# A new order of work inside each step of a fused attention and feed-forward layer

## The chip, the core and the metric

The kernel runs on one core of a Trainium2 chip. The engines named here are PE (TensorE, matmuls and transposes), DVE (VectorE), ACT (ScalarE), POOL (GpSimd) and SP (which starts DMAs). Each runs its own list of instructions in the order written; semaphores hold an instruction back until another engine has got far enough. The metric is the device time of one execution in microseconds (us); lower is better.

## The reference, cut to what matters

Two transformer layers on 4 batches of 1024 tokens with 512 features. The change is inside the first:

```
xn = layernorm(x)
# differential attention, 8 heads: two score maps per head, causal
a1, a2 = softmax(q1 @ k1.T / 8), softmax(q2 @ k2.T / 8)
out    = (a1 - lambda * a2) @ v
out    = out * rsqrt(mean(out**2 over groups of 8) + eps) * (1 - L_INIT)
attn   = out @ wo.T
# feed-forward on the same xn
ffn    = fwht(silu(xn @ W1.T) * (xn @ W3.T)) @ W2.T
x      = x + attn + ffn
```

The second layer (a gated recurrence and 64 routed experts) follows it in time and is not touched.

## The kernel before, in words

`layer0` holds the first layer. For each of 4 batches it makes 64 steps i = 0..63; step i handles head i // 8 and query tile j = i % 8 (128 queries against (j + 1) * 128 keys). Between batches lie 13 slots in which the last work of one batch and the normalization, transposes and values of the next run side by side; after the last batch come 10 slots of last work. Every engine walks the same generator `phases()`, and within a step its work stands in the order of the source: that order is all that sets it. There is no scheduler.

All matmuls of the products are done three times (high times high, low times high, high times low part of fp32 numbers, `three_products`, L59 to L61), so every result that is multiplied again is first split: ACT copies the high part, DVE subtracts it for the low part (`turn_high` L720 and `turn_low` L539 for transposed maps; `proj_high` L734/L736 and `proj_low` L559/L562 for queries and keys), and for weights and the hidden layer POOL makes the low part (L706, L702).

In a step PE does, in this order:

- every second step, the values product of two query tiles of the maps (`values`, L893, into `pv_ps`), which needs the transposed maps `attT`
- the turned part: up to four 128x128 transposes of the combined map of step i - 2 (`turn_map`, L825, into `turn_ps`)
- the gate (even i) or up product (odd i) of the feed-forward: 12 matmuls into `product_ps` (names `w_gate`, `w_up`)
- every second step, the fold (L941), which adds the two halves of the values product after ACT has copied them to `outT` (L765)
- in pair steps, one transpose of `heads_out` (two heads side by side; the pair), into the same `turn_ps`
- the scores (L912, with the causal mask L915)
- a second turned part where the map has over four tiles (i % 8 in 6, 7, 0, 1)
- the down product of the feed-forward: 6 matmuls (`w_down`)
- on even steps up to i = 54, a projection of the next head's queries or keys: 12 matmuls (`w_qk`)
- in pair steps, the output product: 3 matmuls (`w_out`)

Pair steps are i = 16 to 23, 32 to 39, 48 to 55 and the first 8 slots after step 63. `turn_ps` is one bank: a transpose into it waits until DVE has read what was there before. `product_ps` has two banks, which all gate, up, down, projection and output products take in turn (the numbers `gb`), and a product waits until DVE has emptied the bank of the product two before it (`open_bank`, semaphore `z_gb_free`).

The softmax of a step goes through three engines: DVE takes the row maxima of the scores (L660), ACT the exponentials with their sums (L799), DVE the reciprocal of the sums (L591) and from it one factor per row, `comb` (L596); POOL then scales the second map by `comb` (L685) and adds the first (L690). The result is transposed by PE one step later. POOL also raises the mean squares of the pair to the power -0.5 (L694), which DVE's norm of `heads_out` (L609) waits for. POOL's order in step i is: scale and add of step i - 1, power for pair step i + 1, low part of the hidden layer (odd i), low parts of the weights loaded in this step.

`add_y` (L552) adds a down or output product to the layer sum on DVE. The projection, `heads_out` (L643: values product times reciprocal) and the mean square with its epsilon (L630) are DVE's as well.

## Time and profile before

| | |
|---|---|
| device time, median of 3 runs | 3775.64 us (3774.65 to 3775.76) |
| profiled execution | 3770.78 us, its span 3769.0 us |
| first layer's steps and slots, one batch to the next | about 622 us, four times |
| PE busy | 3183.8 us, 84% of the span |
| DVE, POOL, ACT busy | 1951.8, 1859.7, 1364.2 us |
| granted TensorE clock, mean | 0.94 of full speed |

The profile is one execution, taken on the chip. An engine's busy share is no measure of what it costs: in the first layer PE is the engine that is nearly always busy, and what matters there is where it stands idle and for whom. In a timeline a matmul of 512 columns is drawn 0.39 us long, but the next one starts 0.23 us after it at full clock; the drawn end overlaps the next start.

### The profile page before, as it was taken

How to read it: one execution, taken by the hardware profiler on the slowest of the kernel's cores; microseconds unless marked ns; L12 is line 12 of the kernel's file. 1: busy time of each engine (PE TensorE's matmuls, PEld its weight loads, DVE VectorE, ACT ScalarE, POOL GpSimd, SP SyncE). 2: the span in 40 equal slices, each digit the busy share in tenths (PEclk: the TensorE clock that was granted, in tenths of full speed). 3: DMA queues.
4: the chain of work that ended last, by engine and by line, in shares of the span. 5: the costliest groups of instructions: out<-in, count | busy, mean ns of one | idle time of the engine just before them, and what ended most of it. 6: DMA issues, size and time to landing. Idle time of an engine off the chain costs nothing. (4 is left out here: it accounts for less than half of the span.)

```text
span 3769.0 us, 46728 instructions
## 1 busy us (share of the span) xinstructions
PE 3183.8 (84%) x16049; PEld 2443.1 (65%) x16049; DVE 1951.8 (52%) x3951; ACT 1364.2 (36%) x2989; POOL 1859.7 (49%) x1707
## 2 busy tenths in 40 slices
PE   2899999899999979999989999995888983088776
PEld 0677777677777767777767777773776762044443
DVE  6355556645565655655664556565544655811110
ACT  2344444344444424444443444443323321022221
POOL 3256667646576645765773657654222241033333
PEclk9899999999999999999999999997998986589998
DMA  5211111321111141110123111103121111099897
GB/s 156 83 37 43 40 37 43 106 71 45 31 43 45 40 134 40 40 48 29 40 84 98 43 37 40 42 21 121 54 70 67 58 64 60 18 266 246 240 245 177
DMA packets 251183, 301.99 MB, mean 80 GB/s; under 512 B 19664, under 2 KB 168016, under 8 KB 250320
## 3 DMA queue, kind: packets, MB, share of 16 engines
q1 hardware_dynamic: 236624, 263.49, 22.3%
q0 software_dynamic: 14336, 35.66, 4.5%
q8 instruction: 123, 2.02, 0.2%
q14 instruction: 100, 0.82, 0.1%
HBM read 233.46 MB, written 65.57 MB: 79 GB/s over the span
## 5 line engine op out<-in xcount | busy, mean ns | idle before, releaser
L799 ACT ACTIVATE probs<-score_ps,neg_max 128x640 f32<-128x640 f32 (+7 forms) x512 | 374.4, 738 | 363.0 <-DVE neg_max L660 362.5
L690 POOL TENSOR_TENSOR probs<-probs 128x512 f32<-128x512 f32 (+3 forms) x384 | 383.4, 1013 | 10.7
L685 POOL TENSOR_SCALAR probs<-probs,comb 128x512 f32<-128x512 f32 (+3 forms) x384 | 230.0, 607 | 309.2 <-DVE comb L596 301.3
L660 DVE TENSOR_REDUCE neg_max<-score_ps 128x2 f32<-128x256 f32 (+7 forms) x256 | 346.5, 1353 | 58.9 <-PE score_ps L915 55.2
L694 POOL TENSOR_TENSOR out_root<-out_root,neg_half 128x16 f32<-128x16 f32 x128 | 371.8, 2907 | 5.7 <-DVE out_root L630 5.7
L552 DVE TENSOR_TENSOR layer_sum<-product_ps,layer_sum 128x512 f32<-128x512 f32 x384 | 262.4, 684 | 44.7 <-PE product_ps L61 41.6
L912 PE MATMUL score_ps<-keys_all,queries_all 64*128 64x512 f32 (+3 forms) x2304 | 277.2, 363 | 0.0
L539 DVE TENSOR_TENSOR attT<-turn_ps,attT 128x512 fp32r<-128x512 f32 (+3 forms) x384 | 211.6, 551 | 84.5 <-ACT attT L720 84.3
L720 ACT ACTIVATE attT<-turn_ps 128x512 fp32r<-128x512 f32 (+3 forms) x384 | 188.2, 490 | 142.8 <-PE turn_ps L825 142.8
L912 PEld LDWEIGHTS score_ps<-keys_all,queries_all 64*128 64x128 f32 x2304 | 187.8, 185 | 74.0 <-issue 44.7
L59 PE MATMUL product_ps<-xT_hi,w_up 128*128 128x512 f32 x512 | 211.6, 413 | 28.3 <-DVE queries_all L559 20.2
L1676 POOL DMA_INDIRECT out_dram<-e_y,slots x64 | 101.5, 1586 | 263.6 <-DMA out_dram<-e_y,slots 222.4
L59 PE MATMUL product_ps<-w_down,hidden_split 128*128 128x512 f32 x512 | 227.2, 444 | 0.0
L825 PE MATMUL turn_ps<-ident_sb,probs 128*128 128x128 f32 x1152 | 196.3, 280 | 26.4 <-DVE pairT L539 21.4
L59 PE MATMUL product_ps<-xT_hi,w_gate 128*128 128x512 f32 x512 | 211.8, 414 | 0.0
L61 PE MATMUL product_ps<-w_down,hidden_split 128*128 128x512 f32 x512 | 205.3, 401 | 0.0
L60 PE MATMUL product_ps<-w_down,hidden_split 128*128 128x512 f32 x512 | 203.7, 398 | 0.0
L893 PEld LDWEIGHTS pv_ps<-attT,values 128*128 128x128 f32 x1280 | 166.3, 190 | 56.1 <-DVE attT L539 49.8
L59 PE MATMUL product_ps<-xT_hi,w_qk 128*128 128x512 f32 x512 | 201.2, 393 | 0.0
L61 PE MATMUL product_ps<-xT_hi,w_gate 128*128 128x512 f32 x512 | 200.9, 392 | 0.0
L61 PE MATMUL product_ps<-xT_hi,w_up 128*128 128x512 f32 x512 | 200.9, 392 | 0.0
L60 PE MATMUL product_ps<-xT_lo,w_up 128*128 128x512 f32 x512 | 200.3, 391 | 0.0
(248 smaller groups left out, 7676.3 us busy)
## 6 DMA issues: line engine op xcount, KB each, us to landing
e_gate_up<-in_w_gate_dram SPq DMA_DIRECT2D x64, 384.0 KB, 4.0
e_gate_up<-in_w_up_dram SPq DMA_DIRECT2D x64, 384.0 KB, 5.4
e_down<-in_w_down_dram SPq DMA_DIRECT2D x64, 384.0 KB, 6.8
w_stage<-in_wqk_dram SPq DMA_DIRECT2D x64, 256.0 KB, 3.1
w_stage<-in_w1T_dram SPq DMA_DIRECT2D x64, 256.0 KB, 2.6
w_stage<-in_w3T_dram SPq DMA_DIRECT2D x64, 256.0 KB, 2.7
values_by_head<-hidden_split SPq DMA_DIRECT2D x32, 512.0 KB, 3.2
w_stage<-w_transformed SPq DMA_DIRECT2D x64, 256.0 KB, 2.7
```

Of the source, the lines that this page charges most:

```text
L59: pe.matmul(out, w[0], x[0], start=first, stop=False)
L60: pe.matmul(out, w[0], x[1], start=False, stop=False)
L61: return pe.matmul(out, w[1], x[0], start=False, stop=last)
L539: dve.tensor_tensor(out, TT[:, 0:w].rearrange("p (k n) -> p k n", n=P), hi.bitcast(F32), ALU.subtract)\
L552: dve.tensor_tensor(Y[:, t, :], gbank(*key), Y[:, t, :], ALU.add).then_inc(s_gbfree, 1)
L660: dve.tensor_reduce(nmax[:, i % 2, :], score_tile(i % NT), AX.X, ALU.max, negate=True)\
L685: pool.tensor_scalar(PR[:, r, 1, c], PR[:, r, 1, c], comb[:, i % 4:i % 4 + 1], 1.0, ALU.mult, ALU.mult)\
L690: pool.tensor_tensor(PR[:, r, 0, c], PR[:, r, 0, c], PR[:, r, 1, c], ALU.add).then_inc(s_comb, 1)
L694: pool.tensor_tensor(grp[:, t % 4, :], grp[:, t % 4, :], neg_half[:, :], ALU.pow).then_inc(s_oroot, 1)
L799: act.activation(PR[:, i % 2, q, 0:(j + 1) * P], score_tile(j)[:, q, :], ACT.Exp, bias=nmax[:, i % 2, q:q + 1], accum_out=sums[:, i % 16, ...
L825: ins = pe.transpose(TT[:, q * P:(q + 1) * P], v, ident[:, :])
L912: pe.matmul(score_bank(q, j, c0)[:, 0:w], Q[rows, r, qp, j * P:(j + 1) * P], K[rows, r, kp, c0:c0 + w], start=(m == 0), stop=(m == 2 and c ...
```

## The change

Within a step the same instructions are issued in another order. Nothing is added or taken away, on any engine, and POOL's and SP's programs are the same. In a step PE now does: gate or up product, values, turned part, down product, fold, transpose of the pair, scores, second turned part, output product, projection. The banks of `product_ps` are numbered in the new order, so in pair steps the output product comes before the projection. ACT's tanh of the gate product goes ahead of its copy `outT` and of its part of the turned map, its copy of the hidden layer ahead of that of the pair. On DVE:

- adding the output product of the step before comes first, ahead of the projection's low part
- `heads_out` of a group moves from the end of its step to the start of the next
- the gate or up product's multiplication comes ahead of the first turned map
- the reciprocal comes behind the first turned map, the mean square behind it, then the adding of the down product, then `comb`
- then the pair's low part and the row maxima, as before

```diff
@@ gb: the banks in turn @@
                 if has_down(i):
                     gb["D", b, i] = len(gb)
+                if pair_at(i):
+                    gb["W", b, i] = len(gb)
                 if proj_at(i):
                     gb[("P", b) + proj_at(i)] = len(gb)
-                if pair_at(i):
-                    gb["W", b, i] = len(gb)
...
@@ vector @@
+                        if pair_at(i - 1):
+                            add_y(("W", b, i - 1), pair_at(i - 1)[1])
                         if proj_at(i - 1):
                             proj_low(b, *proj_at(i - 1))
-                        if 1 <= i <= STEPS:
-                            r = (i - 1) % 16
-                            dve.wait_ge(s_exp, 2 * (b * STEPS + i))
-                            dve.reciprocal(rsum[:, r, :], sums[:, r, :]).then_inc(s_rs, 1)
-                        if pair_at(i - 1):
-                            add_y(("W", b, i - 1), pair_at(i - 1)[1])
-                        if 1 <= i <= STEPS:
-                            dve.wait_ge(s_rs, b * STEPS + i)
-                            dve.scalar_tensor_tensor(comb[:, i % 4:i % 4 + 1], sums[:, r, 0:1], lam_s[:, 3:4],
-                                                     rsum[:, r, 1:2], ALU.mult, ALU.mult).then_inc(s_cc, 1)
+                        g = group_at(i - 1) if i else None
...
-                        if has_turn(i):
-                            map_low(b, i, 0)
                         if i < STEPS:
                             n, u = gb["GU", b, i], i // 2
...
+                        if has_turn(i):
+                            map_low(b, i, 0)
+                        if 1 <= i <= STEPS:
+                            r = (i - 1) % 16
+                            dve.wait_ge(s_exp, 2 * (b * STEPS + i))
+                            dve.reciprocal(rsum[:, r, :], sums[:, r, :]).then_inc(s_rs, 1)
...
+                        if has_down(i):
+                            p, t4 = divmod(i - 5, 4)
...
+                            add_y(("D", b, i), t)
+                        if 1 <= i <= STEPS:
+                            r = (i - 1) % 16
+                            dve.wait_ge(s_rs, b * STEPS + i)
+                            dve.scalar_tensor_tensor(comb[:, i % 4:i % 4 + 1], sums[:, r, 0:1], lam_s[:, 3:4],
+                                                     rsum[:, r, 1:2], ALU.mult, ALU.mult).then_inc(s_cc, 1)
                         if pair_at(i):
                             turn_low(b, i, 2, OTP[:, 1:2, :], OTP[:, 0:1, :])
...
@@ scalar @@
+                        if i < STEPS and i % 2 == 0:
+                            act.wait_ge(s_gbf, gb["GU", b, i] + 1)
+                            act.activation(sg[:, :], gbank("GU", b, i), ACT.Tanh, scale=0.5).then_inc(s_tanh, 1)
                         g = group_at(i)
...
@@ tensor @@
                     if b is not None:
+                        if i < STEPS:
+                            gate_up(b, i)
                         g = group_at(i)
                         if g is not None:
                             values(b, g)
...
                     if b is not None:
-                        if i < STEPS:
-                            gate_up(b, i)
+                        if has_down(i):
+                            down(b, i)
                         if g is not None:
                             pe.wait_ge(s_ot, b * GROUPS + g + 1)
...
-                        if has_down(i):
-                            down(b, i)
...
+                        if pair_at(i):
+                            output(b, i)
                         if proj_at(i):
                             project(b, *proj_at(i))
-                        if pair_at(i):
-                            output(b, i)
```

PE from the mask of step 15's scores (L915) before the change, over the second turned part and the down product (`w_down`) to the values product of step 16 and its gate product (`w_gate`):

```order
L915 MATMUL score_ps<-maskb,identb 128x128 x2
L825 MATMUL turn_ps<-ident_sb,probs 128x128 x2
L59 MATMUL product_ps<-w_down,hidden_split 128x512
L60 MATMUL product_ps<-w_down,hidden_split 128x512
L61 MATMUL product_ps<-w_down,hidden_split 128x512
L59 MATMUL product_ps<-w_down,hidden_split 128x512
L60 MATMUL product_ps<-w_down,hidden_split 128x512
L61 MATMUL product_ps<-w_down,hidden_split 128x512
L893 MATMUL pv_ps<-attT,values 128x256 x10
L893 MATMUL pv_ps<-attT,values 128x128 x2
L825 MATMUL turn_ps<-ident_sb,probs 128x128 x4
L59 MATMUL product_ps<-xT_hi,w_gate 128x512
```

The same place after the change:

```order
L916 MATMUL score_ps<-maskb,identb 128x128 x2
L826 MATMUL turn_ps<-ident_sb,probs 128x128 x2
L59 MATMUL product_ps<-xT_hi,w_gate 128x512
L60 MATMUL product_ps<-xT_lo,w_gate 128x512
L61 MATMUL product_ps<-xT_hi,w_gate 128x512
```

The down product no longer stands between the scores of step 15 and the values product; the gate product of step 16 does, and the values product follows its twelve matmuls.

PE in step 16, a pair step, before the change, from the end of its gate product over the fold (`outT`), the transpose of the pair (`heads_out`) and the scores to the down product:

```order
L60 MATMUL product_ps<-xT_lo,w_gate 128x512
L61 MATMUL product_ps<-xT_hi,w_gate 128x512
L941 MATMUL pv_ps<-fold,outT 128x64 x2
L825 MATMUL turn_ps<-ident_sb,heads_out 128x128
L912 MATMUL score_ps<-keys_all,queries_all 128x128 x6
L915 MATMUL score_ps<-maskb,identb 128x128 x2
L825 MATMUL turn_ps<-ident_sb,probs 128x128 x3
L59 MATMUL product_ps<-w_down,hidden_split 128x512
```

After the change, from the end of its down product to the output product (`w_out`):

```order
L59 MATMUL product_ps<-w_down,hidden_split 128x512
L60 MATMUL product_ps<-w_down,hidden_split 128x512
L61 MATMUL product_ps<-w_down,hidden_split 128x512
L944 MATMUL pv_ps<-fold,outT 128x64 x2
L826 MATMUL turn_ps<-ident_sb,heads_out 128x128
L913 MATMUL score_ps<-keys_all,queries_all 128x128 x6
L916 MATMUL score_ps<-maskb,identb 128x128 x2
L826 MATMUL turn_ps<-ident_sb,probs 128x128 x3
L59 MATMUL product_ps<-w_out,pairT 128x512
L60 MATMUL product_ps<-w_out,pairT 128x512
```

The transpose of the pair now follows the first turned part after 6 matmuls and the fold, not after 12 and the fold, and the output product follows the second turned part directly.

DVE from the reciprocal of step 15's sums to the end of step 16's maps before the change (L609 is the norm that waits for POOL's power, L539 with `attT` the first turned map, L620 the gate, L630 the mean square):

```order
L591 RECIPROCAL sum_recip<-exp_sums 128x2
L596 SCALAR_TENSOR_TENSOR comb<-exp_sums,lam_sum,sum_recip 128x1
L602 TENSOR_REDUCE out_root<-out_squares 128x16
L609 SCALAR_TENSOR_TENSOR heads_out<-heads_out,out_root 128x128
L539 TENSOR_TENSOR attT<-turn_ps,attT 128x4x128
L620 SCALAR_TENSOR_TENSOR hidden<-gate_tanh,product_ps 128x512
L630 TENSOR_SCALAR out_root<-out_root 128x16
L643 TENSOR_SCALAR heads_out<-pv_ps,sum_recip 128x64 x2
L539 TENSOR_TENSOR pairT<-turn_ps,pairT 128x128
L660 TENSOR_REDUCE neg_max<-score_ps 128x2
L539 TENSOR_TENSOR attT<-turn_ps,attT 128x3x128
```

DVE from the end of step 15 after the change (L615 is now the norm, L624 the gate, L640 the mean square, L661 `comb`, L667 the maxima):

```order
L539 TENSOR_TENSOR attT<-turn_ps,attT 128x2x128
L608 TENSOR_REDUCE out_root<-out_squares 128x16
L615 SCALAR_TENSOR_TENSOR heads_out<-heads_out,out_root 128x128
L624 SCALAR_TENSOR_TENSOR hidden<-gate_tanh,product_ps 128x512
L539 TENSOR_TENSOR attT<-turn_ps,attT 128x4x128
L636 RECIPROCAL sum_recip<-exp_sums 128x2
L640 TENSOR_SCALAR out_root<-out_root 128x16
L552 TENSOR_TENSOR layer_sum<-product_ps,layer_sum 128x512
L661 SCALAR_TENSOR_TENSOR comb<-exp_sums,lam_sum,sum_recip 128x1
L539 TENSOR_TENSOR pairT<-turn_ps,pairT 128x128
L667 TENSOR_REDUCE neg_max<-score_ps 128x2
L539 TENSOR_TENSOR attT<-turn_ps,attT 128x3x128
```

The norm and the gate now stand ahead of the first turned map, and reciprocal, mean square, the sum of the down product and `comb` stand between it and the pair's low part, which stood right behind the gate and `heads_out`.

## Rows read from the trace of the kernel before

**Rows 1.** Busy time by engine in steps 16 to 23: us, engines, granted clock, DMA.
```profile
1515.00:1590.00 75.00, 70.18 (x391) 56.43 (x393) 45.24 (x100) 33.56 (x82) 60.21 (x47) 1.00 0.15 43
```

**Rows 2.** PE's waits in the first layer: us in total, times, longest.
```profile
PE pv_ps L893 <- DVE attT L539: 28.4, 32, 1.2
PE product_ps L59 <- DVE queries_all L559: 20.2, 24, 1.1
PE turn_ps L825 <- DVE pairT L539: 19.7, 30, 1.0
PE turn_ps L825 <- DVE attT L539: 13.8, 10, 2.4
PE product_ps L59 <- DVE keys_all L562: 8.1, 24, 0.4
```

**Rows 3.** Timeline of PE: start, length drawn, what; idle before it in brackets.
```profile
1505.68 0.29 PE L915 MATMUL score_ps<-maskb,identb 128*128 128x128 bf16 x2
...
1507.31 0.39 PE L59 MATMUL product_ps<-xT_hi,w_qk 128*128 128x512 f32 x1
...
1510.40 0.48 PE L59 MATMUL product_ps<-xT_hi,w_up 128*128 128x512 f32 x1
...
1514.93 0.29 PE L915 MATMUL score_ps<-maskb,identb 128*128 128x128 bf16 x2
...
1518.05 1.63 PE L893 MATMUL pv_ps<-attT,values 128*128 128x256 f32 x12 [1.22 <-DVE attT L539]
...
1522.75 0.55 PE L941 MATMUL pv_ps<-fold,outT 128*128 128x64 f32 x4
...
1553.80 0.29 PE L915 MATMUL score_ps<-maskb,identb 128*128 128x128 bf16 x2
...
1559.95 0.28 PE L825 MATMUL turn_ps<-ident_sb,heads_out 128*128 128x128 f32 x1
```

**Rows 4.** Timeline of DVE in steps 14 to 18.
```profile
1506.71 2.01 DVE L660 TENSOR_REDUCE neg_max<-score_ps 128x2 f32<-128x1792 f32 x1
...
1512.60 0.69 DVE L559 SCALAR_TENSOR_TENSOR queries_all<-product_ps,queries_all 128x512 fp32r<-128x512 f32 x1 [3.08 <-ACT queries_all L734]
...
1515.39 2.28 DVE L660 TENSOR_REDUCE neg_max<-score_ps 128x2 f32<-128x2048 f32 x1
...
1539.56 1.26 DVE L609 SCALAR_TENSOR_TENSOR heads_out<-heads_out,out_root 128x128 f32<-128x128 f32 x1
```

**Rows 5.** Timeline of ACT in step 16.
```profile
1521.14 0.37 ACT L765 ACTIVATE outT<-pv_ps 128x256 f32<-128x256 f32 x1
...
1522.94 0.60 ACT L776 ACTIVATE gate_tanh<-product_ps 128x512 f32<-128x512 f32 x1 [0.94 <-PE product_ps L61]
```

**Rows 6.** Timeline of POOL in steps 15 to 21.
```profile
1514.10 1.25 POOL L685 TENSOR_SCALAR probs<-probs,comb 128x512 f32<-128x512 f32 x2
...
1517.55 2.91 POOL L694 TENSOR_TENSOR out_root<-out_root,neg_half 128x16 f32<-128x16 f32 x1
1520.42 1.29 POOL L702 TENSOR_TENSOR hidden_split<-hidden,hidden_split 128x512 fp32r<-128x512 f32 x1
...
1539.38 1.29 POOL L706 TENSOR_TENSOR w_down<-w_stage,w_down 128x512 fp32r<-128x512 f32 x1
...
1550.63 0.75 POOL L685 TENSOR_SCALAR probs<-probs,comb 128x384 f32<-128x384 f32 x1 [1.84 <-DVE comb L596]
...
1552.44 2.91 POOL L694 TENSOR_TENSOR out_root<-out_root,neg_half 128x16 f32<-128x16 f32 x1
...
1568.04 1.21 POOL L685 TENSOR_SCALAR probs<-probs,comb 128x512 f32<-128x512 f32 x2 [5.09 <-DVE comb L596]
...
1570.88 2.90 POOL L694 TENSOR_TENSOR out_root<-out_root,neg_half 128x16 f32<-128x16 f32 x1
```

**Rows 7.** Busy time by engine in two stretches between batches, columns as in rows 1.
```profile
1321.00:1324.00 3.00, 0.97 (x6) 0.80 (x7) 2.18 (x6) 0.39 (x2) 3.00 (x5) 1.00 0.31 90
1324.00:1327.00 3.00, 3.00 (x9) 2.33 (x8) 1.25 (x2) 0.57 (x2) 3.00 (x3) 0.50 0.91 265
```

More of the change, by code:

```diff
@@ L585, in _ @@
                     if b is not None:
+                        if pair_at(i - 1):
+                            add_y(("W", b, i - 1), pair_at(i - 1)[1])
                         if proj_at(i - 1):
                             proj_low(b, *proj_at(i - 1))
[L588 to L597 removed]
+                        g = group_at(i - 1) if i else None
+                        if g is not None:
+                            h = g // 4
+                            dve.wait_ge(s_ox, b * GROUPS + g + 1)
+                            if h % 2 == 0:
+                                at = (b, 16 * (h // 2) + g % 4 * 2 + 1, 2) if h else (b - 1, STEPS + g % 4 * 2 + 1, 2)
+                                if at[0] >= 0:
+                                    dve.wait_ge(s_ttf, tt[at] + 1)
+                            for q in range(2):
+                                tile = 2 * (g % 4) + q
+                                r = (h * NT + tile) % 16
+                                ins = dve.tensor_scalar(O[:, tile, h % 2 * DH:(h % 2 + 1) * DH],
+                                                        PV[:, 2 * P + q * DH:2 * P + (q + 1) * DH], rsum[:, r, 0:1], None, ALU.mult)
+                            ins.then_inc(s_oxf, 1)
                         if pair_at(i + 2):
@@ L631, in _ @@
                                .then_inc(s_ms, 1)
-                        g = group_at(i)
-                        if g is not None:
-                            h = g // 4
-                            dve.wait_ge(s_ox, b * GROUPS + g + 1)
-                            if h % 2 == 0:
-                                at = (b, 16 * (h // 2) + g % 4 * 2 + 1, 2) if h else (b - 1, STEPS + g % 4 * 2 + 1, 2)
-                                if at[0] >= 0:
-                                    dve.wait_ge(s_ttf, tt[at] + 1)
-                            for q in range(2):
-                                tile = 2 * (g % 4) + q
-                                r = (h * NT + tile) % 16
-                                ins = dve.tensor_scalar(O[:, tile, h % 2 * DH:(h % 2 + 1) * DH],
-                                                        PV[:, 2 * P + q * DH:2 * P + (q + 1) * DH], rsum[:, r, 0:1], None, ALU.mult)
-                            ins.then_inc(s_oxf, 1)
                     if hb is not None and 2 <= s < 2 + NT:
@@ L773, in _ @@
                     if b is not None:
-                        if i < STEPS and i % 2 == 0:
-                            act.wait_ge(s_gbf, gb["GU", b, i] + 1)
-                            act.activation(sg[:, :], gbank("GU", b, i), ACT.Tanh, scale=0.5).then_inc(s_tanh, 1)
-                        if pair_at(i):
-                            at = (b, i - 1) if i % 16 else (b, i - 9) if i > 16 else (b - 1, STEPS + 7)
-                            if ("W",) + at in gb:
-                                act.wait_ge(s_gbf, gb[("W",) + at] + 1)
-                            turn_high(b, i, 2, OTP[:, 0:1, :])
                         if i < STEPS and i % 2:
@@ L790, in _ @@
                             act.activation(hidden_slot(u)[:, 0, :], hf[:, u % 2, :], ACT.Copy).then_inc(s_hh, 1)
+                        if pair_at(i):
+                            at = (b, i - 1) if i % 16 else (b, i - 9) if i > 16 else (b - 1, STEPS + 7)
+                            if ("W",) + at in gb:
+                                act.wait_ge(s_gbf, gb[("W",) + at] + 1)
+                            turn_high(b, i, 2, OTP[:, 0:1, :])
                         if has_second(i):
```

11 lines of the change are left out of this document (4 added, 7 removed).

## The prediction

> **What bounds the kernel now.** I read the busy shares of the first layer first, then PE's waits there, then the timelines of steps 14 to 23 of one batch, engine by engine. In steps 16 to 23 PE works 70.18 of 75 us at a granted clock of 1.00, its 2.4 GHz level, and POOL, next, 60.21 [rows 1]. So there a microsecond that PE waits is a microsecond of the result, and nothing else can be won, since the change takes no instruction away. The reader is to see in the list of waits how little that is: 28.4 us before the values product, 20.2 + 8.1 before the up product, 19.7 and 13.8 before transposes, over all four batches [rows 2]. The rest of the question is which new waits the order makes.
>
> **What goes.** The values product waits 32 times (after steps 7, 15, 23 and so on) for the low part of the second turned map, which DVE does after the long row maxima. Idle time is counted from a matmul's drawn end, and the next was due 0.16 before that (0.39 drawn; from start to start 0.23, as 1507.31 to 1510.40 holds twelve and four turns of 0.09 [rows 3]), so PE loses 28.4 + 32 x 0.16 = 33 us. Now the gate product stands between: 12 x 0.23 = 2.8 us. After step 15 the values product starts 3.12 us after the mask matmuls [rows 3]; in the new order it is due after mask and two turns (0.26) plus 2.8, which is 3.1. The wait goes. The up product waits 48 times, in pair steps, for the bank of a projection that ACT and DVE must split first; here turns stand before it, drawn too long by some 0.24, an estimate, so 28.3 + 48 x 0.24 = 40 us. Now two products before it comes the output product, which DVE adds first thing: this goes too. Of the ten waits of a turned map for a turned map four, in step 62, go with the gate's new place, an estimate of 5 us. Together 78 us, 2.1%.
>
> **What comes instead.** All times in this part count from the end of the scores (the mask's start plus 0.12) of the step named.
>
> 1. The down product of an odd step now follows the projection by two places instead of the up product doing so, and waits for the same bank. From the scores of step 14, PE is there after projection and turns, 3.09 us (1507.31 to 1510.40), plus 2.8 of the up product: 5.95. DVE starts the maxima 0.17 after the scores (before, 0.74 later than that, behind other work), and from there to the end of the queries' low part it took 1506.71 to 1513.29, 6.58 us [rows 3, 4]: 6.75. Wait 0.8 in steps 15, 31 and 47, 0.6 in step 7 (no square on ACT); after narrower scores none. 4 x (3 x 0.8 + 0.6) = 12 us.
>
> 2. Step 16 (and 32, 48), from the scores of step 15. PE is at the fold after 0.14 of turns, 4.70 for gate, values and turned part (1518.05 to 1522.75, in the other order) and 1.47 for six matmuls of the down product at 0.245: 6.3. ACT came to `outT` 5.75 after the maxima began (1515.39 to 1521.14), and the tanh of 0.60 now goes ahead [rows 4, 5]: `outT` ends near 6.8, the fold waits 0.5. Then the transpose of the pair needs `turn_ps`, that is DVE's first turned map, behind the gate, behind the norm, behind POOL's power. `comb` of step 14 used to come right after its exponentials; now it comes behind the sum of step 15's down product, some 0.3 us before zero. POOL took 1514.10 to 1520.46 from the scaling to the end of the power, 6.36 us, so the power ends at 6.2. At that moment POOL goes straight on with the hidden layer's low part (1520.42), 1.29 us [rows 6], and a norm that meets such an instruction is held to its end: the one at 1539.56 took 1.26 us beside the weight's low part of 1539.38, and both end within 0.15 of each other [rows 4, 6]. So the norm ends at 7.6, and the gate and the map, 0.69 each (what DVE takes for 128 x 512, as for the queries), at 8.9, where the transpose was due at 7.2: 1.6. After it DVE still has mean square (held by the weights' low parts, to 6.2 + 3 x 1.29 = 10.1), sum 0.69 and `comb` 0.2 before the pair's low part, 0.28: 11.2. The second turned part is due at 9.7, so it waits 1.5 where up to 1.1 was lost before: 0.4 more. 0.5 + 1.6 + 0.4 = 2.5, twelve times: 30 us.
>
> 3. Step 17, still from the scores of step 15: `comb` at 10.9, POOL's 6.36 and some, power at 17.6, one weight's low part ahead of the norm to 18.9, then the norm's own 0.3, gate and map 1.3: 20.4. PE is due at 11.2 + 0.9 (turns, output product) + 2.7 + 2.8 + 0.4 + 1.5 = 19.5. 0.9 x 12 = 11 us.
>
> 4. Steps 20, 22, 23. PE comes from the scores of step 19 to the transpose of the pair in 6.03 us with no wait (1553.92 to 1559.95, the same blocks in another order) [rows 3]. POOL took 1550.63 to 1555.35, 4.72, from scaling to power; with `comb` 0.15 before zero the power ends at 4.6, the hidden layer's low part at 5.9, norm, gate and a map of three tiles at 7.0: wait 0.9. In step 22 POOL's part is 1568.04 to 1573.78, 5.74 [rows 6], and `comb` comes 0.5 before zero: 5.3, 6.6, then 8.0 against some 6.7 of PE, which has four more matmuls of the values and a turn than in step 20: 1.2. In step 23 weights' low parts hold the norm instead: about 1.0. 3.1 x 12 = 37 us.
>
> Sum of the new waits 12 + 30 + 11 + 37 = 90 us; net 90 - 78 = +12 us. The slots between batches I put at nothing: the down product moves from behind the transpose to before the fold, and POOL's powers pace these slots either way. If that cover is gone, one down product of 1.5 us is bare in each of four: 6 us. The number no row shows in its new place is how long the norm and the mean square stand behind POOL: between nothing (they get in first) and a whole 1.29 us. I take the whole, by the row at 1539.56. The lower end takes 0.8 and about 0.4 off step 16, all off 17 and 20, 1.1 and 0.3 off 22 and 23, twelve times each: together 53 us. The upper end is that each of the new waits is half as long again, as these chains have no slack put in for starts: +45.
>
> The profiled execution took 3770.8 us, of which the span is 3769.0; 3770.8 + 12 = 3782.8. The median of the runs is 4.9 above the profiled one, so the forecast is 3787 us, 0.3% slower.
>
> **Rivals.** A: POOL's chain does not land on PE. The norm gets in before POOL's next instruction, or the powers come earlier than I have them because the steps before are longer. For it: POOL is idle a fifth of the time [rows 1]. Against: power and next instruction stand back to back [rows 6]. Then the new waits are 90 - 53 = 37, net -41: 3735 us. This is the other side, and it decides at one point, whether the norm in steps 16, 20 and 22 ends later than 6.5, 5.0 and 5.5 us after the scores.
>
> B: the clock falls in steps 16 and 17. Between batches, after 3 us in which PE worked 0.97, the next 3 us ran at 0.50, the 1.2 GHz level [rows 7]; the waits of step 16 are as long (0.5, 1.6 and 1.5 within some 5 us), though with more work between. Some 2.5 us lost each time, an estimate from 5 us of matmuls at half the clock, twelve times: +30, 3817 us. The Trainium skill ("TensorE: Matmul & The Clock Gate", Part 1) says that the array's clock is held down unless its recent work releases it; the trace agrees with its 0.50. By that rule the time would be this rival's; by the 1.00 of rows 1, over steps that hold waits of up to 1.2 us already, it is the forecast's. The clock rows decide.
>
> C: the change does not do what it is for: the exponentials' chain paces the steps, and waits only change their names. Then the time stays, 3776 us. Against it: PE's idle is under a tenth.
>
> **How the numbers follow.** Forecast 0.53, with its own range 3765 to 3810; A 0.27; B 0.14; C 0.06. 0.2% is 7.5 us, about what a measurement can tell from no change. Faster: 0.25 of A and 0.05 of the forecast, 0.30. Within: 0.17 of the forecast, C, and 0.02 of A, 0.25. Slower: 0.31 of the forecast and B, 0.45. The range reaches into A and B: 3738 to 3822 us.
>
> **What would show it.** In PE's waits the rows for the values product and for the up product in pair steps nearly vanish (under 8 us together, of 56.7). In their place stand a down product that waits for the queries' or keys' low part (about 10 us), a fold that waits for `outT` in steps 16, 32 and 48, and above all transposes of `heads_out` that wait for a turned map or the norm, some 50 us; `comb` no longer takes over 1 us in any number, and the norm does. I am wrong if the norm follows the power at once in steps 16 to 22, if the transposes of the pair do not wait, or if the granted clock in steps 16 to 23 is under 1.00.

## The result, and the profile after

The changed kernel takes 3798.2 us (median of 9 runs, 3783.8 to 3811.5) against 3773.5 us of the kernel before in the same sessions: ratio 1.0074, with an interval of 1.0058 to 1.009. It is 0.7% slower, a loss of 24.7 us between the medians. The forecast was 3787 us, a loss of 12, and the range 3738 to 3822.

The profiled execution has a span of 3794.2 us, 25.2 more than before. All of it lies in the first layer: from the mask matmuls of the first step to those of the last (256 steps and three sets of slots) it takes 2420.5 us (161.59 to 2582.08) where it took 2393.65 (160.74 to 2554.38), 26.8 more. This stretch is called the steps' time below.

What PE waits for in the first layer now (us in total, times, longest), to be held against [rows 2]:

```profile
PE turn_ps L826 <- DVE attT L539: 49.1, 55, 1.8
...
PE turn_ps L826 <- DVE pairT L539: 22.8, 20, 1.7
PE pv_ps L894 <- DVE attT L539: 11.6, 5, 2.9
PE product_ps L59 <- DVE queries_all L559: 9.8, 16, 0.7
PE product_ps L59 <- DVE pairT L539: 8.0, 10, 0.9
PE pv_ps L944 <- ACT outT L769: 6.9, 16, 0.5
```

The values product waited 32 times and now 5 times, only in the slots between batches and after the last. The up product's two rows are gone: the 16 waits for the queries are those of the down product. In their place stands the first row: transposes that wait for a turned map on DVE, 49.1 us now and 13.8 before (16.4 with the slots after the last batch, which the rows here take in).

The stretch that decides is step 16 (and 32 and 48, which look alike). PE's timeline of the changed kernel (start, length drawn, what; idle before it and what ended it), from step 15 to the projection of step 16, against [rows 3]:

```profile
1529.26 0.50 PE L59 MATMUL product_ps<-w_down,hidden_split 128*128 128x512 f32 x1 [0.66 <-DVE queries_all L559]
...
1532.43 0.29 PE L916 MATMUL score_ps<-maskb,identb 128*128 128x128 bf16 x2
...
1539.44 0.66 PE L944 MATMUL pv_ps<-fold,outT 128*128 128x64 f32 x4 [0.50 <-ACT outT L769]
1541.04 0.30 PE L826 MATMUL turn_ps<-ident_sb,heads_out 128*128 128x128 f32 x1 [0.94 <-DVE attT L539]
...
1543.15 0.52 PE L826 MATMUL turn_ps<-ident_sb,probs 128*128 128x128 f32 x3 [1.12 <-DVE pairT L539]
1543.42 0.47 PE L59 MATMUL product_ps<-w_out,pairT 128*128 128x512 f32 x1
...
1545.29 0.63 PE L61 MATMUL product_ps<-xT_hi,w_qk 128*128 128x512 f32 x1
...
1548.52 0.39 PE L59 MATMUL product_ps<-xT_hi,w_up 128*128 128x512 f32 x1
...
1579.32 0.30 PE L826 MATMUL turn_ps<-ident_sb,heads_out 128*128 128x128 f32 x1 [0.77 <-DVE attT L539]
...
1598.35 0.30 PE L826 MATMUL turn_ps<-ident_sb,heads_out 128*128 128x128 f32 x1 [0.80 <-DVE attT L539]
```

Three waits, 0.50, 0.94 and 1.12 us, stand within some four microseconds. Behind them the matmuls of the projection are drawn 0.63 long instead of 0.39. The windows there (us, then busy time of PE, PEld, DVE, ACT, POOL, granted clock, DMA share, GB/s), with columns as in [rows 1, 7], say why:

```profile
1538.00:1541.00 3.00, 1.59 (x9) 0.93 (x7) 2.35 (x6) 1.87 (x5) 3.00 (x4) 1.00 0.00 0
1541.00:1544.00 3.00, 1.85 (x14) 1.43 (x15) 2.33 (x5) 0.57 (x2) 2.15 (x3) 0.98 0.46 127
1544.00:1547.00 3.00, 3.00 (x9) 2.30 (x7) 1.15 (x2) 1.61 (x7) 3.00 (x4) 0.50 0.13 48
1547.00:1550.00 3.00, 3.00 (x14) 2.51 (x13) 0.65 (x2) 0.60 (x1) 3.00 (x2) 0.95 0.00 0
```

PE worked 1.59 and 1.85 of 3 us, and then the granted clock is 0.50, the 1.2 GHz level. The same happens behind each of the twelve steps 16, 32 and 48; before, the clock was 1.00 throughout these steps [rows 1].

What held PE up is on DVE and POOL. DVE in step 16, then two norms in steps 20 and 22, against [rows 4]:

```profile
1538.86 0.83 DVE L615 SCALAR_TENSOR_TENSOR heads_out<-heads_out,out_root 128x128 f32<-128x128 f32 x1
...
1540.21 0.68 DVE L539 TENSOR_TENSOR attT<-turn_ps,attT 128x512 fp32r<-128x512 f32 x1
...
1540.88 1.20 DVE L640 TENSOR_SCALAR out_root<-out_root 128x16 f32<-128x16 f32 x1
1542.00 0.68 DVE L552 TENSOR_TENSOR layer_sum<-product_ps,layer_sum 128x512 f32<-128x512 f32 x1
...
1542.72 0.28 DVE L539 TENSOR_TENSOR pairT<-turn_ps,pairT 128x128 fp32r<-128x128 f32 x1
...
1576.72 1.38 DVE L615 SCALAR_TENSOR_TENSOR heads_out<-heads_out,out_root 128x128 f32<-128x128 f32 x1 [1.04 <-POOL out_root L695]
...
1595.62 1.38 DVE L615 SCALAR_TENSOR_TENSOR heads_out<-heads_out,out_root 128x128 f32<-128x128 f32 x1 [2.27 <-POOL out_root L695]
```

POOL in the same places, against [rows 6]:

```profile
1535.38 2.91 POOL L695 TENSOR_TENSOR out_root<-out_root,neg_half 128x16 f32<-128x16 f32 x1
1538.26 1.28 POOL L703 TENSOR_TENSOR hidden_split<-hidden,hidden_split 128x512 fp32r<-128x512 f32 x1
1539.50 1.32 POOL L707 TENSOR_TENSOR w_gate<-w_stage,w_gate 128x512 fp32r<-128x512 f32 x1
1540.78 1.27 POOL L707 TENSOR_TENSOR w_out<-w_stage,w_out 128x512 fp32r<-128x512 f32 x1
...
1576.66 1.30 POOL L703 TENSOR_TENSOR hidden_split<-hidden,hidden_split 128x512 fp32r<-128x512 f32 x1
```

The power ends at 1538.29, POOL goes straight on, and the norm that starts at 1538.86 ends only at 1539.69, next to the end of the hidden layer's low part (1539.54). The mean square at 1540.88, 0.15 us where nothing is beside it, ends with the low part of `w_out`, and keeps the down product's sum and the pair's low part waiting. In steps 20 and 22 DVE waits for the power, and the norm then takes 1.38 us. Over the first layer the norm (count, busy us, mean ns) went from the first row to the second:

```profile
L609 DVE SCALAR_TENSOR_TENSOR heads_out<-heads_out,out_root 128x128 f32<-128x128 f32 x120 | 49.6, 413 | 1.4 <-POOL out_root L694 1.4
```

```profile
L615 DVE SCALAR_TENSOR_TENSOR heads_out<-heads_out,out_root 128x128 f32<-128x128 f32 x126 | 91.1, 723 | 56.5 <-POOL out_root L695 56.5
```

### The profile page after: what moved, and what is told of

It reads as the page before. It is cut to its first block and busy times, and to the rows that moved or that the text cites. A ratio compares the mean times of both kernels' runs of the same rounds, so it can differ in the third digit from the quotient of the medians.

```text
span 3794.2 us, 46728 instructions
## 1 busy us (share of the span) xinstructions
PE 3209.5 (85%) x16049; PEld 2464.1 (65%) x16049; DVE 1919.8 (51%) x3951; ACT 1363.9 (36%) x2989; POOL 1850.1 (49%) x1707
## 5 line engine op out<-in xcount | busy, mean ns | idle before, releaser
L686 POOL TENSOR_SCALAR probs<-probs,comb 128x512 f32<-128x512 f32 (+3 forms) x384 | 222.1, 587 | 662.1 <-DVE comb L661 660.9
L667 DVE TENSOR_REDUCE neg_max<-score_ps 128x2 f32<-128x256 f32 (+7 forms) x256 | 347.2, 1356 | 114.7 <-PE score_ps L916 112.7
L539 DVE TENSOR_TENSOR attT<-turn_ps,attT 128x512 fp32r<-128x512 f32 (+3 forms) x384 | 212.8, 554 | 104.2 <-ACT attT L721 100.7
L59 PE MATMUL product_ps<-xT_hi,w_qk 128*128 128x512 f32 x512 | 212.4, 415 | 0.2
L61 PE MATMUL product_ps<-xT_hi,w_qk 128*128 128x512 f32 x512 | 205.5, 401 | 0.0
L60 PE MATMUL product_ps<-xT_lo,w_qk 128*128 128x512 f32 x512 | 205.3, 401 | 0.0
L59 PE MATMUL product_ps<-xT_hi,w_up 128*128 128x512 f32 x512 | 200.8, 392 | 0.0
L61 PE MATMUL product_ps<-xT_hi,w_up 128*128 128x512 f32 x512 | 200.0, 391 | 0.0
```

The costliest lines, as they stand in the source:

```text
L59: pe.matmul(out, w[0], x[0], start=first, stop=False)
L60: pe.matmul(out, w[0], x[1], start=False, stop=False)
L61: return pe.matmul(out, w[1], x[0], start=False, stop=last)
L539: dve.tensor_tensor(out, TT[:, 0:w].rearrange("p (k n) -> p k n", n=P), hi.bitcast(F32), ALU.subtract)\
L667: dve.tensor_reduce(nmax[:, i % 2, :], score_tile(i % NT), AX.X, ALU.max, negate=True)\
L686: pool.tensor_scalar(PR[:, r, 1, c], PR[:, r, 1, c], comb[:, i % 4:i % 4 + 1], 1.0, ALU.mult, ALU.mult)\
```

## The experiments

Theory: the late factors (reciprocal and `comb`) push POOL's power, and with it norm, turned map and transpose of the pair, onto PE's path, and the waits so made in step 16 bring the clock down behind it; gate product first, down product between and output product ahead of the projection each help. Rivals: the loss behind step 16 has nothing to do with the clock; the factors pace nothing; one of the other three parts does the harm. Each run changes a few lines, and the table gives the ratio of the times with its interval. The steps' time is compared with 2393.65 before and 2420.5 of the changed kernel.

| run | median us | ratio to before | steps' time, us more than before |
|---|---|---|---|
| the change | 3798.2 | 1.0074 (1.0058 to 1.009) | +26.8 |
| 1 spare matmuls in the waits of step 16 | 3785.3 | 1.0023 (1.0006 to 1.0039) | +12.5 |
| 2 factors early | 3734.6 | 0.9894 (0.9869 to 0.9918) | -28.3 |
| 3 output product behind projection | 3877.0 | 1.0282 (1.0255 to 1.0309) | +105.5 |
| 4 down product late | 3952.0 | 1.0473 (1.0448 to 1.0497) | +180.1 |
| 5 before, with late factors | 3843.1 | 1.0174 (1.0148 to 1.02) | +68.6 |
| 6 norm late | 3779.4 | 1.0013 (0.9998 to 1.0029) | +3.6 |
| 7 factors early, down product late in steps 7, 15, ... | 3722.6 | 0.986 (0.9836 to 0.9884) | -48.8 |
| 8 factors early, outT first in step 16 | 3735.0 | 0.9893 (0.987 to 0.9916) | -32.1 |
| 9 factors early, gate product behind | 3849.1 | 1.0189 (1.017 to 1.0207) | +78.1 |
| 10 as 7, before the second turned part | 3728.4 | 0.9884 (0.9866 to 0.9903) | -41.0 |
| 11 as 10, norm late | 3728.7 | 0.9875 (0.9856 to 0.9894) | -38.3 |
| 12 as 10, mean square last | 3711.9 | 0.9841 (0.9825 to 0.9857) | -54.1 |

**1. Spare matmuls in the waits.** In steps 16, 32 and 48, ahead of the fold, the transpose of the pair and the second turned part:

```
+ if 16 <= i < STEPS and i % 16 == 0:
+     pe.wait_ge(s_exp, 2 * (b * STEPS + i))
+     for _ in range(2):        # 3 and 4 at the other two places
+         pe.matmul(SC[:, 2, :], xT[0][:, 0, 0:P], xT[0][:, 0, 0:D], start=True, stop=True)
```

> The changed kernel with 9 spare matmuls of 128x512 on PE in each of steps 16, 32 and 48 (2 ahead of the fold, 3 ahead of the transpose of the pair, 4 ahead of the second turned part), where PE stands idle for about 0.5, 0.9 and 1.1 us; their results are not used. Theory 1, clock: these waits make the clock fall to 0.50 right behind them, and the output product and projection that follow take 22 us longer in the whole run (1.7, 1.35 and 2.5 us in steps 16, 32, 48, four times). With PE kept at work the clock stays at 1.00 there, the spare matmuls lie in waits, and the time falls by 15 to 22 us: 3776 to 3783 us, ratio to the kernel before 1.001 to 1.003. Theory 2: output product and projection are late for another reason (weights, or a bank) and the low clock has no part in it: then the spare matmuls save nothing and cost up to 108 x 0.23 = 25 us where they stick out: 3798 to 3823 us.

The window of step 16's projection and PE's rows there and in step 17:

```profile
1534.00:1537.00 3.00, 3.00 (x14) 2.44 (x14) 1.16 (x2) 1.91 (x7) 3.00 (x3) 1.00 0.20 68
```

```profile
1529.03 0.62 PE L944 MATMUL score_ps<-xT_hi 128*128 128x512 f32 x2
...
1533.74 0.47 PE L59 MATMUL product_ps<-w_out,pairT 128*128 128x512 f32 x1
...
1537.24 0.39 PE L59 MATMUL product_ps<-xT_hi,w_up 128*128 128x512 f32 x1
...
1542.70 0.30 PE L826 MATMUL turn_ps<-ident_sb,heads_out 128*128 128x128 f32 x1 [0.74 <-DVE attT L539]
```

PE does more work and the kernel is faster: the clock is 1.00 in all twelve places. From output product to up product it now takes 1533.74 to 1537.24, 3.5 us, where the changed kernel took 5.10 (1543.42 to 1548.52); in steps 32 and 48 the mean over the batches fell from 4.76 and 5.92 to 3.52. So the low clock costs (1.59 + 1.24 + 2.40) x 4 = 21 us. Only 14.3 of that came back, mainly because in step 17 the transpose of the pair now waits 0.74 us, where it waited 0.11: with PE slowed, the power had not been late there. Theory 2 falls. The median, 3785, is just over the interval expected.

**2. Factors early.** On DVE, `comb` and reciprocal back at the head of the step:

```
  proj_low(b, *proj_at(i - 1))
+ dve.reciprocal(rsum ...)                    # was behind map_low(b, i, 0)
  g = group_at(i - 1) ...                     # heads_out
+ dve.scalar_tensor_tensor(comb ...)          # was behind add_y(("D", b, i), t)
  if pair_at(i + 2): ...                      # sum of squares
```

> The changed kernel with the reciprocal and comb put back ahead of the sum of squares (reciprocal behind the projection's low part, comb behind heads_out); all else as changed. Theory 1 (the prediction's): late factors delay POOL's chain to the power, and so norm, first turned map and transpose of the pair; with early factors the power in step 16 ends some 1.5 us sooner or more, the transposes of the pair no longer wait (48 us and more of waits of transposes for turned maps before, under 20 now), step 16 has no stall long enough for the clock, which stays at 1.00 (22 us back): 3725 to 3750 us, ratio 0.987 to 0.994, faster than the kernel before. Theory 2: the factors are not what paces steps 16 to 23, the outputs' copy and the second turned part are: 3790 to 3800 us, with the clock still at 0.50 behind step 16.

One part undone, and the rest of the change is worth 1.06%. The steps' time fell by 55 us from that of the change. Step 16 in this run, PE's timeline and the window behind it:

```profile
1509.27 0.66 PE L944 MATMUL pv_ps<-fold,outT 128*128 128x64 f32 x4 [0.51 <-ACT outT L769]
1510.59 0.30 PE L826 MATMUL turn_ps<-ident_sb,heads_out 128*128 128x128 f32 x1 [0.67 <-DVE attT L539]
```

```profile
1511.00:1514.00 3.00, 2.85 (x20) 2.28 (x21) 2.03 (x5) 1.98 (x8) 3.00 (x4) 1.00 0.48 157
```

The 1.12 us wait of the second turned part is gone, the transposes of steps 20 and 22 no longer wait (these steps are 1.06 and 0.99 us shorter in the mean), and the clock stays at 1.00 behind steps 16 and 32. It still falls behind step 48 in all four batches, behind the same two waits of 0.51 and 0.67 us; in the second batch the window there is

```profile
1176.00:1179.00 3.00, 3.00 (x12) 2.36 (x11) 1.65 (x4) 1.68 (x7) 3.00 (x4) 0.50 0.34 104
```

POOL's waits for `comb` show the cause, the change first, then this run:

```profile
POOL probs L686 <- DVE comb L661: 644.7, 241, 7.1
```

```profile
POOL probs L686 <- DVE comb L611: 276.2, 109, 6.5
```

From the end of the scores of the step before, POOL's power now ends at 3.8 us in step 16, 1.3 in step 20 and 1.5 in step 22 (means), where it ended at 5.7, 4.4 and 4.8 in the changed kernel. Theory 1 holds in size too, except that the transpose in step 16 still waits 0.67 (the norm there stands behind a sum of squares that waits for ACT, and ends at 6.9 instead of 7.1), and the clock is not up everywhere.

**3. Output product behind the projection.** The same three places as in the change's diff (banks, DVE's sums, PE), each turned back.

> The changed kernel with the output product back behind the projection, in the banks' numbers, on PE and on DVE. Theory 1 (the prediction's): the up product in pair steps then waits again for the low part of the queries or keys, about 0.85 us in each of 48 places: +40 us, 3838 us, ratio 1.018; in the waits of PE a row of about 28 us for the up product comes back. Theory 2: the wait only hides another one (the transposes of the pair, one step later, are late anyway by about as much), so the time stays within 10 us of the changed kernel: 3790 to 3810 us. The clock behind step 16 falls in both.

It costs 79 us of steps' time over the change, twice theory 1. PE's waits:

```profile
PE product_ps L59 <- DVE queries_all L559: 54.5, 40, 2.9
...
PE product_ps L59 <- DVE keys_all L562: 24.1, 24, 1.2
```

The waits are those foreseen, but up to 2.9 us long: step 23 alone grew by 3.4 us in the mean, and the clock fell there too in some batches. Theory 2 falls.

**4. Down product late.** `down(b, i)` behind `turn_map(b, i, 1)` on PE, its sum behind `map_low(b, i, 1)` on DVE.

> The changed kernel with the down product back behind the second turned part on PE, and its sum last on DVE. Theory 1 (the prediction's): the down product is the cover for the copy outT and for the power's chain; without it the fold waits some 1 us more in each of 32 places and the transpose of the pair up to 1.5 us more, while comb, no longer behind the sum of the down product, comes earlier by up to 0.8 us: 3800 to 3840 us. The wait of the down product for the projection's bank (9.8 us) goes in either case, since it then stands two blocks later. Theory 2: comb behind the down product's sum is what costs; freed of it the transposes of the pair wait less and the time falls below 3785 us.

Far outside: 153 us of steps' time over the change. PE's waits, three groups of which are new or grown:

```profile
PE turn_ps L826 <- DVE attT L539: 130.1, 122, 2.3
...
PE product_ps L59 <- DVE layer_sum L552: 30.5, 62, 1.1
PE pv_ps L942 <- ACT outT L769: 28.3, 78, 1.4
```

With the gate product first, little but the down product stands between the turned part and the next transpose; without it PE waits for turned maps 122 times and for the copy `outT` 78 times, and products wait for banks that DVE empties last. Theory 1's mechanism, at some four times its upper end; theory 2 falls.

**5. The kernel before, with late factors only.** DVE's reciprocal behind the gate or up multiplication, `comb` ahead of the pair's low part; no other line.

> The kernel before with only the late factors: reciprocal behind the gate or up product's multiplication, comb ahead of the pair's low part; PE, ACT and everything else as before. Theory 1: late factors delay POOL's power and with it the transposes of the pair in any order of PE: in the changed kernel putting the factors back early took 55 us off the steps, of which some 20 were the clock behind step 16. Here: 3810 to 3835 us, ratio 1.008 to 1.015, with long waits of transposes for turned maps in pair steps. Theory 2: late factors hurt only where the down product stands ahead of them on DVE (its sum holds comb until PE has done the product); the kernel before has slack in its waits for values and up product: 3770 to 3790 us.

69 us more of steps' time: late factors hurt in the old order too, more than theory 1 said, and theory 2 falls. The waits are spread otherwise than expected: 26.6 us of transposes for turned maps, 31.9 for the pair's low part, 28.0 for POOL's adding. DVE's norm there takes 799 ns in the mean instead of 413:

```profile
L601 DVE SCALAR_TENSOR_TENSOR heads_out<-heads_out,out_root 128x128 f32<-128x128 f32 x121 | 96.7, 799 | 46.3 <-POOL out_root L695 46.3
```

**6. Norm late.** In the change, the norm moved behind the multiplication and `map_low(b, i, 0)`.

> The changed kernel with the norm of heads_out moved behind the gate or up product's multiplication and the first turned map on DVE; factors still late. Theory 1 (the prediction's held norm): gate and map, 0.69 us each, no longer stand behind a norm that waits for the power and is then held; the transpose of the pair waits for the norm alone, some 0.7 to 1.3 us less in steps 17, 20 and 22, little in step 16 where the map waits for ACT anyway: 3760 to 3785 us. Theory 2: the power itself comes too late, whatever stands behind the norm, and the norm is now held by the next POOL instruction as well: within 8 us of the changed kernel, 3790 to 3806 us.

The steps' time falls by 23 us: that much hung on the norm's place in front of gate and map, the clock's part in it included. Step 20 is 0.94 us shorter in the mean, step 23 0.42; step 16 is not (9.28 us against 9.31), and the clock still falls in 9 of the 12 places.

**7, 10. The down product of steps 7, 15, 31, 47 and 63.** With the factors early, there alone behind the second turned part (7), or between scores and that part (10):

```
+ late = i % NT == NT - 1 and i < STEPS and not pair_at(i)
- if has_down(i): down(b, i)
+ if has_down(i) and not late: down(b, i)
  ...                                    # fold, pair, scores
+ if has_down(i) and late: down(b, i)    # 10; in 7 behind turn_map(b, i, 1)
```

> The changed kernel with the factors early, and in steps 7, 15, 31, 47 and 63 alone the down product behind the second turned part, its sum behind the second map. Theory 1: there the down product waits 0.6 to 0.8 us for the bank of the queries' low part (9.8 us in 16 places), and holds scores, maxima and with them the power of step 16 back by its 1.5 us; both go, 10 us for the first and up to 8 us for the transpose of the pair in step 16: 3715 to 3728 us against 3734.6 with the factors early alone. Theory 2: it is the chain of exponentials that paces step 15 and 16, the wait only moves to the gate or values product of the next step: 3730 to 3740 us.

> The changed kernel with the factors early, and in steps 7, 15, 31, 47 and 63 alone the down product between the scores and the second turned part (in the run before this it stood behind that part, 3722.6 us). Theory 1: the second turned part of these steps waited 1.05 to 1.2 us for the first map's low part, 19 us in 16 places; the down product of 1.5 us lies over this wait, which goes: 3700 to 3710 us. Theory 2: the wait moves one place on (the values product of the next step then waits for the second map, or the transposes of step 16 for the power): 3715 to 3726 us.

Run 7 did what theory 1 said. Run 10 did not (3728.4 us, just over the interval of its theory 2), though its step 15 waits went: the first fifteen steps of a batch take 111.5 us against 112.5 in run 7. The loss is behind step 16, whose DVE and clock rows are

```profile
1502.45 1.16 DVE L645 TENSOR_SCALAR out_root<-out_root 128x16 f32<-128x16 f32 x1
```

```profile
1501.00:1504.00 3.00, 2.04 (x16) 1.23 (x14) 2.97 (x5) 1.09 (x4) 3.00 (x4) 1.00 0.05 13
1504.00:1507.00 3.00, 2.45 (x8) 2.10 (x9) 1.55 (x5) 1.54 (x6) 3.00 (x4) 0.59 0.57 162
```

The mean square is held there again, the second turned part waits 0.87 us, and the clock falls in 8 of the 12 places. In run 7 it fell in none.

**8. `outT` first.** With the factors early, in steps 16, 32 and 48 ACT's `outT` and map ahead of the tanh, DVE's map ahead of the gate.

> The changed kernel with the factors early, and in steps 16, 32 and 48 alone ACT's copy outT and its part of the first turned map ahead of the tanh, and on DVE the first turned map ahead of the gate's multiplication. Theory 1: the fold's wait for outT there (6.9 us in 16 places) and part of the transpose's wait for the map (about 0.7 us each) go, some 1 us in each of 12 places, and the clock of step 49, which still falls in some, stays up: 3718 to 3728 us against 3734.6. Theory 2: the transpose of the pair then waits for the norm, behind POOL, by as much: 3730 to 3738 us.

No difference to run 2 that the medians show (3735.0 and 3734.6), though the clock now stays up behind step 48 and the steps' time is 3.8 us less: step 16 is 0.53 us shorter in the mean, step 17 0.37 longer. Most of the wait moved, as theory 2 said: the transpose of the pair in step 16 waits 0.65 us and the second turned part 0.92 (means).

**9. Gate product behind the turned part.** With the factors early, `gate_up` behind `turn_map(b, i, 0)` on PE, ACT's tanh and DVE's multiplication behind the map.

> The changed kernel with the factors early, and the gate or up product back behind the first turned part (ACT's tanh behind its part of the map, DVE's multiplication behind the map's low part); down and output product stay in their new places. Theory 1 (the prediction's): the gate product is what hides the second turned map's low part from the values product; without it the values product waits again after steps 7, 15, 23 and so on, 28 to 33 us: 3760 to 3775 us against 3734.6, and PE's waits have a row of 25 us or more for the values product after these steps. Theory 2: the early factors alone give most of the gain, and the place of the gate product little, since down and output product cover enough: 3732 to 3745 us.

The foreseen row is there, at three times the size, and the time, 3849, is far over the interval of theory 1:

```profile
PE pv_ps L894 <- DVE attT L539: 96.8, 57, 2.5
```

In steps 7, 15 and so on no product then stands between the second turned part and the values product, and the clock falls behind some of these waits as well.

**11. Norm late on top of 10.**

> As the run with the down product between scores and second turned part, and the norm of heads_out behind the gate's or up product's multiplication and the first turned map as well. Theory 1: with early factors the norm still waits for the power in steps 17 and 23, where transposes of the pair wait 0.4 and 0.9 us; gate and map no longer stand behind it: 4 to 12 us less than that run. Theory 2: with early factors the norm is no longer in the way, and a later norm only makes the transposes of the pair wait: 0 to 10 us more than that run.

No gain (steps' time 2.7 us longer, medians equal): with early factors the norm is out of the way, and a later one makes the transposes wait for it.

**12. Mean square last.** On top of 10, the mean square of the pair at the end of the step, behind `map_low(b, i, 1)`.

> As the run with the down product between scores and second turned part in steps 7, 15, 31, 47 and 63, and on DVE the mean square of the pair at the end of its step, behind the second turned map. Theory 1: in that run the mean square of step 16 took 1.16 us instead of 0.16 beside POOL's low part of w_out; it held the down product's sum, the pair's low part and so the second turned part, which waited 0.87 us, and the clock fell right behind. Moved, it holds nothing that PE waits for: 0.9 us less in each of 12 steps, the clock stays at 1.00 behind step 16, which gave 22 us in the changed kernel and some 14 us in that run: 3700 to 3712 us against 3728.4. Theory 2: the transpose of the pair, 0.65 us late there, is enough for the clock, or the row maxima now stand behind the held mean square of the step before: 3720 to 3735 us.

Theory 1, to the upper end of its interval. In step 16 the sum follows the map at once, the second turned part does not wait, and the clock stays at 1.00:

```profile
1496.00 0.69 DVE L539 TENSOR_TENSOR attT<-turn_ps,attT 128x512 fp32r<-128x512 f32 x1
1496.61 0.68 DVE L552 TENSOR_TENSOR layer_sum<-product_ps,layer_sum 128x512 f32<-128x512 f32 x1
...
1499.54 0.87 DVE L669 TENSOR_SCALAR out_root<-out_root 128x16 f32<-128x16 f32 x1
```

```profile
1497.00:1500.00 3.00, 2.85 (x20) 2.27 (x20) 1.94 (x5) 1.74 (x7) 3.00 (x4) 1.00 0.56 171
```

The mean square is still held, 0.87 us, but neither PE nor POOL waits for it there. This is the fastest version: 1.6% under the kernel before.

## Why the prediction was right, and where it was not

The time came out 11 us over the forecast, inside its own range of 3765 to 3810; the loss itself, 0.7%, is more than twice the 0.3% that was forecast. The waits were nearly right one by one. What it got wrong is the clock.

- **What goes, 78 us.** The values product's waits in the steps and all waits of the up product are gone, as foreseen. The list of waits says so, and runs 3 and 9 bring them back. Not "under 8 us together": 11.6 us of values waits remain, all in the slots. The 78 holds four values waits in the slots that did not go (5 us with their drawn ends), and leaves out twelve waits of 0.27 us before the second turned part of steps 17, 33 and 49, which did go (also 5 with theirs).
- **Down product of an odd step, 12 us.** 9.8 us of idle in 16 places, plus 0.16 each for the drawn ends as in the prediction: 12.4.
- **Step 16, 2.5 us each.** Foreseen, from the scores of step 15: fold wait 0.5, `outT` done at 6.8, power 6.2, norm 7.6, map 8.9, pair's low part 11.2. Measured from 1532.55: 0.50, 6.84 (`outT` ends at 1539.39), 5.74, 7.14, 8.34, 10.45. The transpose waited 0.94 (1.1 with its drawn end) instead of 1.6, the second turned part 1.12 (1.3, of which 1.1 was lost before). The mean square was held, as written. Together 0.66 + 1.1 + 0.2, twelve times: 24 us.
- **Step 17, 0.9 us each.** It did not show in the changed kernel, 0.11 us, because PE itself was late from the low clock. With the clock kept up (run 1) it is 0.74, or 0.9 with the drawn end.
- **Steps 20, 22, 23, 0.9, 1.2 and 1.0.** 0.77 and 0.80 in the rows of steps 20 and 22, and 0.62 in the mean of step 23; with drawn ends 0.9, 1.0 and 0.8, together 32 us.
- **The held norm.** Taken as whole; the norm's mean went from 413 to 723 ns, and in steps 16, 20 and 22 it ended 7.1, 5.8 and 6.2 us after the scores, later than the 6.5, 5.0 and 5.5 from which rival A was to be decided. A falls. C falls by run 2, which leaves the exponentials as they are and takes 55 us off the steps.
- **The slots, nothing.** From the last mask of a batch to the first of the next the three sets together take 3.8 us more. The values waits there grew from 3.3 to 8.7 us, but the waits for `outT`, 5.7 before, are gone, and those of the next batch's transposes fell from 32.4 to 25.5; all of PE's listed waits there come to 60.7 us before and 61.6 now.
- **The clock, 1.00: the step that failed.** The prediction argued that steps with waits of up to 1.2 us had kept 1.00 [rows 1]. Each of the three waits of step 16 is shorter than that, but they stand close together, and the clock fell in all twelve places. This is rival B's mechanism, given 0.14. Its price was 21 us, not 30, and it hid the 11 us of step 17. The Trainium skill ("TensorE: Matmul & The Clock Gate", Part 1) says that the array's clock is held down unless its recent work releases it; the 0.50 in the windows agrees.

With the clock kept up, run 1, the steps' time is 12.5 us over before, and the forecast's own net of the waits was +12; the low clock then adds 14.3. That match is partly luck. By the terms as measured, run 1 has 12 + 24 + 11 + 32 and 5 in the slots, 84 against 78 that go: +6, half of the 12.5. In the changed kernel they come to 12 + 24 + 1 + 32 + 4 + 21 = 94 against 78, +16 of the 26.8 measured; where the other 11 lie is open. Idle time alone, without drawn ends, says it more plainly: in the steps PE stood idle 72.8 us before and 71.1 in the changed kernel. There the waits cancel, and the 21 of the clock and the 4 of the slots are nearly the whole loss. So the forecast was near the result because a net of +12 that the waits did not have stood in for a clock that it put at nothing, and because the low clock hid a wait that had been counted.

What the prediction did not see is how unequal the parts are. Late factors alone cost 69 us in the old order and 55 in the new one. The rest of the change is worth 1.06% (0.9894, 0.9869 to 0.9918), and its parts lean on each other: with the gate product put back behind the turned part, the other two in place, the kernel loses 106 us of steps' time to run 2. The output and the down product were put back only with the late factors still in (runs 3 and 4, 79 and 153 us); what each is worth beside early factors is not shown, but for the down product of five steps, which is better late (run 7).

## What to carry to other kernels

Put a factor that starts a long chain on another engine first in its step, and work that nobody waits for soon last: two instructions of 0.15 and 0.2 us were the difference between 0.7% slower and 1.1% faster. Look at waits that stand close together as a group, and at the granted clock behind them: the three of step 16 (2.56 us of idle, twelve times: 31 us) cost another 21 us in clock, though each is shorter than waits that had cost none. Their sum alone does not tell when the clock falls (next section). And when a change has several parts, undo one at a time, since their sum can hide a part that is worth more than the whole.

## What the runs showed of the hardware that was not expected

The granted clock went to 0.50 in twelve of twelve places behind waits of 0.50, 0.94 and 1.12 us within some four microseconds. Nine spare matmuls in the gaps, some 2 us of work, kept it up in all twelve. Smaller groups go either way: behind 0.51 and 0.67 it stayed at 1.00 in eight places and fell in four (run 2, steps 48), behind 0.65 and 0.87 it fell in eight of twelve (run 10), behind 0.65 and 0.92 in none (run 8). So neither the longest wait nor the sum decides alone, and what else does is open. A mean square of 128x16 with one input, 0.15 us alone, took 1.20 and 1.16 beside POOL's two-input subtraction of 128x512, as the norm did (1.38): an instruction with one input is held as well. What POOL is doing matters: in the steps before the change, 48 norms that began inside POOL's scaling by `comb`, which has one such input, took 0.28 us in the mean, as long as alone, and 15 that began inside a low part's subtraction took 1.25.
